# Last step of the silu of w and v split between ScalarE and GpSimd, and the squares of o moved on ScalarE, in a gated slot attention kernel

## The chip, the cores and the metric

The kernel runs on one core of a Trainium2 chip. Its time is the device time of one execution in microseconds (us). The kernel before took 2337.76 us, the median of three runs (2333.80 to 2338.34). A core has a matrix engine (TensorE, PE in the rows), an elementwise engine that also reads PSUM (VectorE, DVE), an activation engine (ScalarE, ACT), a third engine for elementwise work in SBUF (GpSimd, POOL), and SyncE (SP), which here only issues transfers. Each works through its own list of instructions in order and waits for the others by semaphores.

## The reference

Four sequences of 512 rows and 256 columns go through one layer of gated slot attention with 16 heads, and then through a small int8 feed-forward part. Cut to what matters:

```
q, k = short_conv(h @ Wq, cq), short_conv(h @ Wk, ck)     # 4 taps along time, then silu
v, w = short_conv(h @ Wv, cv), short_conv(h @ Ww, cv)
g    = log_sigmoid(h @ Wf1 @ Wf2);  beta = sigmoid(h @ Wb);  w = l2norm(w)
for each head, for each time t:
    Sk = Sk * exp(g_t) + k_t (beta_t w_t);   Sv = Sv * exp(g_t) + (beta_t w_t) v_t
    o_t = softmax(q_t Sk * SCALE) Sv
o = o * rsqrt(mean(o * o) + eps) * norm_w * sigmoid(h @ Wg1 @ Wg2 + bg2)
x = layernorm(x + o @ Wo);   x = layernorm(x + ffn(x))
```

silu(y) is y * sigmoid(y), and sigmoid(y) is (tanh(y/2) + 1) / 2. The kernel computes (tanh(y/2) + 1) * y; the factor of 2 is taken up elsewhere. So the last step of a silu is "plus one, then times y". The squares of o are what the mean of o * o is summed from.

## The kernel before, in words

The scan over time is rewritten by blocks that double: levels 0 to 6 inside a chunk of 128 rows, two more across the four chunks of a sequence. A unit of work is one head of one sequence; there are 64. The program is a pipeline of slots. In each slot four units are in the works: `u1` (projections, convolutions and silus of w, q and k; gates), `u2` (v; scores of keys and queries, solved down the levels into V_ps), `u3` (softmax, then mixing up the levels: W on GpSimd, mix_ps on TensorE, A2 on VectorE; outputs o), `u4` (norm and gate of o, output product, sum over heads in `acc`). There are 67 slots: the first four and the last three are written out, the others are a hardware loop over 15 heads with four slots in its body. 61 slots (number 3 to 63) have all four units.

Inside a slot each engine's order is written out by hand, in a row of steps `r` = 0 to 8, one for each level. What matters here:

- TensorE in step r: `level_scores(r)` adds into `V_ps` (L627, L649); `turn_U` transposes U (L618); at r = 2 it transposes v (L708, waits for `silu_done` of v), at r = 3 it transposes w (L708, waits for `silu_done` of w), at r = 4 it transposes oN (L708, waits for `vN_done`) and then makes the k projection; `mix_products(r + 1)` (L681) ends the step and waits for `W_step`. At r = 1 stands the q projection (L594). Ahead of step 0 stand the v and w projections, the turn of aN, the key-query products (L702), and one product for the gates (L1246), which waits for the three convolution taps of v.
- VectorE: the U growth of `u2` (L458, L466, L519), the taps of v and w (L473), then by step `descend(r)` (L560: multiplies V_ps), `mix` (L587), taps of q and k, `gates` (L509), `values` (L528: writes vN from the turned v), and others.
- GpSimd: four small instructions for the factor `rms` of the norm (L823 to L830), then for i = 0 to 6 in turn `grow_W(i)` (L311) and the masked copy `A_lev` (L840); `grow_W(i)` waits until TensorE has done `mix_products(i)`, and `mix_products(i + 1)` waits for it. After that the factor `fac` and the products that end the silus of q (L503, two instructions on 128x256) and k (L499 or L503).
- ScalarE: evacuations of PSUM, tanh (L355), the plus-one of q and k (L359), and at a slot's end the squares of oN (L985, four instructions with a sum each, which the reads of the accumulator follow).

At a head's first slot there is further work: ScalarE rounds the new weights (`w_hi`, L902) and GpSimd takes the rest (`w_lo`, L815).

For q and k the last step of silu is already split: ScalarE adds one, GpSimd multiplies. For w and v VectorE does both in one instruction form, twice for each (`silu_w` L483, `silu_v` L492). The lines that the change and the prediction touch:

```
nc.vector.scalar_tensor_tensor(dst, by_parity(th[:, 0, :], e), 1.0, by_parity(conv[:, 0, :], e), ALU.add, ALU.mult)   # L483
nc.scalar.activation(th[:, i % 2, :], th[:, i % 2, :], ACT.Copy, bias=1.0).then_inc(plus_done, 1)                       # L359
nc.gpsimd.tensor_tensor(w, w, block_tot(u3.par, lev, 0), ALU.mult).then_inc(W_step, 1)                                  # L311
```

Of the kernel before, what the change touches and what calls it, by code (L numbers as in the profile page):

```python
# [64 lines left out]
def wait(eng, sem, value):  # L65

    if not isinstance(value, int) or value > 0:
        eng.wait_ge(sem, value)


def build(nc, x, Wq, Wk, Wv, Ww, cq, ck, cv, Wf1, Wf2, Wb, Wg1, Wg2, bg2, norm_w, Wo,
# [14 lines left out]
    with ExitStack() as ctx:  # L86
        def sb(name, shape, dt=F32):
            return stacks[-1].enter_context(nc.sbuf_tensor(name, shape, dt))
# [77 lines left out]
        A2 = sb("A2", [P, C, P])  # L166
        oN = sb("oN", [P, T])

        ssqo = sb("ssqo", [P, 2, C])
        rms = sb("rms", [P, 2, C])  # L170
        tg = sb("tg", [P, T])
# [102 lines left out]
        def by_parity(ap, e):  # L274

            one = ap.rearrange("p (q e t) -> p q e t", e=2, t=P)[:, :, e, :]
            return bass.AP(one.tensor, one.offset + P - 1, [list(one.ap[0]), list(one.ap[1]), [-1, P]]) if e else one
# [24 lines left out]
        def grow_W(pool, u3, lev):  # L302

            w = after_odd(W[:, :], lev)
            if lev == 0:
                pool.wait_ge(aT_done, u3.count(1, 1))
                pool.wait_ge(decay_step, u3.count(8, 8))
            else:
                pool.wait_ge(W_step, u3.count(8, lev))
            pool.wait_ge(mix_ps_ready, u3.count(7, 1 + lev))  # L310
            nc.gpsimd.tensor_tensor(w, w, block_tot(u3.par, lev, 0), ALU.mult).then_inc(W_step, 1)  # L311
# [37 lines left out]
        def tanh(act, u, i):  # L349
            if i == 3:  # L350
                act.wait_ge(qk_done, u.count(3, 1))
            if i == 0:
                wait(act, qk_done, u.count(3, 0))
            act.wait_ge(conv_step, u.count(12, 3 * i + 3))
            nc.scalar.activation(th[:, i % 2, :], conv[:, CONV_BUF[i], :], ACT.Tanh, scale=0.5).then_inc(tanh_done, 1)  # L355
            if i in (1, 2):

                act.wait_ge(tanh_done, u.count(4, i + 1))
                nc.scalar.activation(th[:, i % 2, :], th[:, i % 2, :], ACT.Copy, bias=1.0).then_inc(plus_done, 1)  # L359

        def exp_scores(act, u3):

# [111 lines left out]
                                           ALU.mult, ALU.add).then_inc(conv_step, 1)  # L474


        def silu_w(dve, u):

            dve.wait_ge(tanh_done, u.count(4, 1))
            wait(dve, mix_ps_ready, u.count(7, 1 - 14))  # L480
            for e in range(2):
                dst = wT[:, u.par % 2, e * T // 2:(e + 1) * T // 2].rearrange("p (q t) -> p q t", q=2)
                nc.vector.scalar_tensor_tensor(dst, by_parity(th[:, 0, :], e), 1.0, by_parity(conv[:, 0, :], e),  # L483
                                               ALU.add, ALU.mult).then_inc(silu_done, 1)

        def silu_v(dve, u):

            dve.wait_ge(tanh_done, u.count(4, 4))
            wait(dve, vT_ps_ready, u.count(1, 0))
            for e in range(2):  # L490
                src = (x_.rearrange("p (q e t) -> p q e t", e=2, t=P)[:, :, e, :] for x_ in (th[:, 1, :], conv[:, 2, :]))
                nc.vector.scalar_tensor_tensor(by_parity(vT[:, :], e), next(src), 1.0, next(src), ALU.add, ALU.mult)\  # L492
                    .then_inc(silu_done, 1)

        def silu_qk(pool, u, i):
            pool.wait_ge(plus_done, u.count(2, i))
            wait(pool, A_ps_ready, u.count(4, 0))
            if i == 1:
                nc.gpsimd.tensor_tensor(qk[:, 0, :], th[:, 1, :], conv[:, 1, :], ALU.mult).then_inc(qk_done, 1)  # L499
                return  # L500
            for e in range(2):
                t_, c_ = (x_.rearrange("p (q e t) -> p q e t", e=2, t=P)[:, :, e, :] for x_ in (th[:, 0, :], conv[:, 0, :]))
                nc.gpsimd.tensor_tensor(by_parity(qk[:, 1, :], e), t_, c_, ALU.mult).then_inc(qk_done, 1)  # L503
# [275 lines left out]
        def _(pool):  # L779
# [30 lines left out]
            for s in slots(pool, H, B):  # L810
                u1, u2, u3, u4 = s.u1, s.u2, s.u3, s.u4
                if u1 and s.j == 0:

                    pool.wait_ge(high_done, 2 * u1.h + 1)
                    nc.gpsimd.tensor_tensor(w_lo[:, 0:3], w_raw[:, 0:3], w_hi[:, 0:3].bitcast(F32), ALU.subtract)\  # L815
                        .then_inc(low_done, 1)
                if u4:

                    r = rms[:, u4.par % 2, :]
                    z = Z[:, u4.par, :]  # L820
                    wait(pool, acc_done, u4.count(4, -4))
                    pool.wait_ge(a_done, u4.count(4, 4))
                    nc.gpsimd.tensor_tensor(r, z, z, ALU.mult).then_inc(rms_step, 1)  # L823
                    pool.wait_ge(rms_step, u4.count(4, 1))
                    nc.gpsimd.tensor_tensor(r, r, consts[:, 2, :], ALU.mult).then_inc(rms_step, 1)
                    pool.wait_ge(rms_step, u4.count(4, 2))
                    pool.wait_ge(osq_done, u4.count(4, 4))
                    nc.gpsimd.tensor_tensor(r, r, ssqo[:, u4.par % 2, :], ALU.add).then_inc(rms_step, 1)
                    pool.wait_ge(rms_step, u4.count(4, 3))
                    nc.gpsimd.tensor_tensor(r, r, consts[:, 1, :], ALU.pow).then_inc(rms_step, 1)  # L830
                for i in range(IN_CHUNK):
                    lev = IN_CHUNK - 1 - i
                    if u3:
                        grow_W(pool, u3, i)
                    if u2:
                        if i == 0:
                            wait(pool, V_ps_ready, u2.count(9, 0))
                            pool.wait_ge(A_done, u2.count(4, 4))
                        dst = A_lev[:, lev].rearrange("p c (n l) -> p c n l", l=1 << lev)
                        nc.gpsimd.tensor_tensor(dst, diag_after_odd(lev), mask_cols(lev), ALU.mult)\  # L840
                            .then_inc(Alev_done, 1)
                if u3:
                    grow_W_ends(pool, u3)
                if u1 and s.j == 0:
                    pool.wait_ge(high_done, 2 * u1.h + 2)
                    nc.gpsimd.tensor_tensor(w_lo[:, 3], w_raw[:, 3], w_hi[:, 3].bitcast(F32), ALU.subtract)\
                        .then_inc(low_done, 1)
                if u1:

                    f = fac[:, u1.par, :]  # L850
                    pool.wait_ge(wN_step, u1.count(4, 4))
                    nc.gpsimd.tensor_tensor(f, ssq[:, u1.par % 2, :], consts[:, 0, :], ALU.add).then_inc(fac_step, 1)
                    pool.wait_ge(fac_step, u1.count(3, 1))
                    nc.gpsimd.tensor_tensor(f, f, consts[:, 1, :], ALU.pow).then_inc(fac_step, 1)
                    silu_qk(pool, u1, 1)
                    pool.wait_ge(fac_step, u1.count(3, 2))
                    if s.n == 0 and s.edge:
                        pool.wait_ge(beta_step, 2 + NT)
                    bt = beta[:, u1.par * C:(u1.par + 1) * C, bass.ds(u1.h, 1)].rearrange("p c o -> p (c o)")
                    nc.gpsimd.tensor_tensor(f, f, bt, ALU.mult).then_inc(fac_step, 1)  # L860
                    silu_qk(pool, u1, 2)
# [15 lines left out]
        def _(act):  # L877
# [18 lines left out]
            for s in slots(act, H, B):  # L896
# [42 lines left out]
                for r in range(LEVELS):  # L939
                    if u2 and r in (0, 2, 4, 5):  # L940
                        evac_UT(act, u2, (2, 2, 3, 3, 4, 5)[r])
                    if u1 and r == 1:
                        tap(act, u1, 1)
                    if u1 and r == 3:
# [33 lines left out]
                    nc.scalar.activation(V[:, :], V_ps[:, :], ACT.Copy).then_inc(V_done, 1)  # L978
                if u1:
                    tanh(act, u1, 2)  # L980
                if u3:

                    act.wait_ge(oN_done, u3.count(1, 1))
                    for c in range(C):
                        nc.scalar.activation(unused_chunk(c), oN[:, c * P:(c + 1) * P], ACT.Square,  # L985
                                             accum_out=ssqo[:, u3.par % 2, c:c + 1]).then_inc(osq_done, 1)

            act.wait_ge(ffn["q_in"], 48)
            for i, dst in enumerate((wg_r, wu_r, wd_r)):
# [29 lines left out]
        def _(dve):  # L1019
# [23 lines left out]
            for s in slots(dve, H, B):  # L1043
# [33 lines left out]
                for r in range(1, LEVELS):  # L1077
# [3 lines left out]
                        mixable(dve, u3, r - 1)  # L1081
                    if u2 and r == 1 and u3:
                        mix(dve, 0)
                    if u2 and r == 1:
                        silu_v(dve, u2)
                    if u1 and r == 2:
                        silu_w(dve, u1)
                    if u1 and r == 3:
                        gates(dve, u1)
                    if u1 and r == 4:  # L1090
                        conv_tap(dve, u1, 1, 1)
                    if u1 and r in (6, 7):
# [2 lines left out]
                        gate_products(dve, u1, 1)  # L1095
                    if u3 and 1 < r < 8 or u3 and r == 1 and not u2:
                        mix(dve, r - 1)
                    if u1 and r == 3:
                        conv_tap(dve, u1, 1, 0)
                    if u2 and r == 4:  # L1100
                        values(dve, u2)
                    if u1 and r == 4:
# [280 lines left out]
```

## Time and profile before

| | |
|---|---|
| median of three runs | 2337.76 us |
| the profiled execution, its own time | 2341.29 us |
| its span | 2339.6 us |
| TensorE busy, VectorE busy | 2040.0 us (87%), 1966.1 us (84%) |
| ScalarE busy, GpSimd busy | 1208.3 us (52%), 1114.0 us (48%) |
| distance of one slot's start from the next, inside a head | 31.3 to 31.5 us for two of four; 32.4 to 33.8 for the head's first; 34.4 to 35.2 for the last |
| loop over heads and the slots around it | from about 50 to 2150 us of the span; the rest is setup and the feed-forward part |

"Busy" is the time in which an engine has an instruction under way; of a matmul the end is modelled. A slot's start is taken as the start of VectorE's `reduce_max` (L1055). The slot from 1141.22 to 1172.70 us is the one that the text follows: it is the third of a head, with all four units and TensorE at its full clock. The last slot of a head is longer because the loop turns behind it.

### The profile page before, as it was taken

How to read it: one execution, taken by the hardware profiler on the slowest of the kernel's cores; microseconds unless marked ns; L12 is line 12 of the kernel's file. 1: busy time of each engine (PE TensorE's matmuls, PEld its weight loads, DVE VectorE, ACT ScalarE, POOL GpSimd, SP SyncE). 2: the span in 40 equal slices, each digit the busy share in tenths (PEclk: the TensorE clock that was granted, in tenths of full speed). 3: DMA queues.
4: the chain of work that ended last, by engine and by line, in shares of the span. 5: the costliest groups of instructions: out<-in, count | busy, mean ns of one | idle time of the engine just before them, and what ended most of it. 6: DMA issues, size and time to landing. Idle time of an engine off the chain costs nothing.

```text
span 2339.6 us, 48157 instructions
## 1 busy us (share of the span) xinstructions
PE 2040.0 (87%) x12192; PEld 1652.6 (71%) x12192; DVE 1966.1 (84%) x4955; ACT 1208.3 (52%) x3359; POOL 1114.0 (48%) x1741
## 2 busy tenths in 40 slices
PE   7789899898989899898989899898989898997576
PEld 6577777677777777677777777677777677776465
DVE  1899889898989899898989899898989898995555
ACT  2455555555555556554555555555555555553322
POOL 4355545455444554445545454445545454544233
PEclk7899999999999999999999999999999999998688
DMA  2000000000000000000000000000000000000000
GB/s 56 1 11 5 10 4 10 7 6 11 5 12 5 10 4 13 5 8 10 5 12 5 12 5 9 5 10 7 5 13 5 12 5 10 4 5 1 16 18 18
DMA packets 41834, 21.82 MB, mean 9 GB/s; under 512 B 13744, under 2 KB 41520, under 8 KB 41520
## 3 DMA queue, kind: packets, MB, share of 16 engines
q1 hardware_dynamic: 41520, 18.10, 2.9%
q8 instruction: 141, 2.31, 0.4%
q14 instruction: 173, 1.42, 0.2%
HBM read 15.99 MB, written 2.10 MB: 8 GB/s over the span
## 4 chain that ended last, share of the span: by engine, by line
DVE 44%; issue 24%; PE 23%; POOL 3%; ACT 2%; DVEq 2%; DMA 1%; SPq 0%; POOLq 0%; ACTq 0%
DVE conv L473 12%; DVE U L458 5%; PE proj_ps L594 5%; DVE A L587 5%; DVE wT L466 4%; DVE tot L519 3%; DVE wT L483 3%; PE proj_ps L1246 3%; DVE V_ps L560 3%; DVE acc L540 2%; PE work_ps L708 2%; PE V_ps L649 2%; PE V_ps L627 2%; PE mix_ps L681 2%; ACT conv L346 2%
## 5 line engine op out<-in xcount | busy, mean ns | idle before, releaser
L473 DVE SCALAR_TENSOR_TENSOR conv<-proj_ps,coef,conv 128x511 f32<-128x511 f32 (+2 forms) x576 | 422.4, 733 | 64.1 <-ACT conv L346 59.5
L311 POOL TENSOR_TENSOR W<-W,tot 128x256 f32<-128x256 f32 x384 | 256.1, 667 | 368.7 <-PE mix_ps L681 363.1
L840 POOL TENSOR_TENSOR A_lev<-A,masks 128x256 f32<-128x256 f32 x448 | 332.9, 744 | 162.0 <-ACT A L375 162.0
L594 PE MATMUL proj_ps<-hT_hi,w_hi 128*128 128x512 f32 x512 | 238.5, 466 | 108.7 <-issue 47.7
L681 PE MATMUL mix_ps<-W,U 128*128 128x128 f32 x1792 | 309.4, 294 | 13.0 <-POOL W L311 6.3
L649 PE MATMUL V_ps<-A_lev,UT 128*128 128x128 f32 x1792 | 288.7, 284 | 31.7 <-DVE V_ps L560 31.6
L681 PEld LDWEIGHTS mix_ps<-W,U 128*128 128x128 f32 x1792 | 250.7, 191 | 59.9 <-POOL W L311 40.5
L649 PEld LDWEIGHTS V_ps<-A_lev,UT 128*128 128x128 f32 x1792 | 240.0, 191 | 61.0 <-issue 52.1
L587 DVE COPY_PREDICATED A<-masks,mix_ps 128x256 f32<-128x256 uint32 x448 | 269.1, 601 | 6.6 <-PE mix_ps L681 6.6
L390 ACT ACTIVATE UT<-tr_ps 128x512 f32<-128x512 f32 (+1 forms) x256 | 139.3, 544 | 172.8 <-PE tr_ps L618 170.7
L466 DVE TENSOR_TENSOR wT<-wT,tot 128x128 f32<-128x128 f32 x768 | 208.0, 313 | 14.8
L594 PE MATMUL proj_ps<-hT_lo,w_hi 128*128 128x512 f32 x512 | 213.2, 416 | 0.0
L594 PE MATMUL proj_ps<-hT_hi,w_lo 128*128 128x512 f32 x512 | 213.1, 416 | 0.0
L560 DVE TENSOR_TENSOR V_ps<-V_ps,tot 128x256 f32<-128x256 f32 x384 | 168.6, 439 | 52.7 <-PE V_ps L649 52.5
L594 PEld LDWEIGHTS proj_ps<-hT_hi,w_hi 128*128 128x128 f32 x512 | 102.7, 201 | 154.4 <-issue 132.0
L346 ACT ACTIVATE conv<-proj_ps,coef 128x512 f32<-128x512 f32 x192 | 131.2, 683 | 138.9 <-PE proj_ps L594 138.9
L503 POOL TENSOR_TENSOR qk<-th,conv 128x256 f32<-128x256 f32 x128 | 91.0, 732 | 234.1 <-ACT th L359 234.1
L375 ACT ACTIVATE A<-work_ps,fac 128x512 f32<-128x512 f32 (+3 forms) x256 | 128.2, 530 | 125.9 <-PE work_ps L702 125.7
L702 PE MATMUL work_ps<-qk 128*128 128x512 f32 (+3 forms) x512 | 178.2, 450 | 0.9 <-ACT A L375 0.9
L355 ACT ACTIVATE th<-conv 128x512 f32<-128x512 f32 x256 | 161.9, 632 | 26.6 <-DVE conv L473 24.7
L311 POOL TENSOR_TENSOR W<-W,gT 128x256 f32<-128x256 f32 x64 | 54.1, 845 | 236.0 <-PE mix_ps L681 236.0
L458 DVE COPY U<-wT 128x256 f32<-128x256 f32 x448 | 161.2, 360 | 2.3
(181 smaller groups left out, 4868.3 us busy)
## 6 DMA issues: line engine op xcount, KB each, us to landing
acc<-in_L_attn_hidden_states SPq DMA_DIRECT2D x1, 2048.0 KB, 8.4
w_raw<-in_L_attn_Ww SPq DMA_DIRECT2D x16, 128.0 KB, 3.0
w_raw<-in_L_attn_Wq SPq DMA_DIRECT2D x16, 128.0 KB, 2.2
w_raw<-in_L_attn_Wk SPq DMA_DIRECT2D x16, 128.0 KB, 2.3
w_raw<-in_L_attn_Wv SPq DMA_DIRECT2D x16, 128.0 KB, 2.1
wo_raw<-in_L_attn_Wo SPq DMA_DIRECT2D x16, 128.0 KB, 2.0
out_x<-acc SPq DMA_DIRECT2D x4, 512.0 KB, 2.9
wf_head<-in_L_attn_Wf SPq DMA_DIRECT2D x16, 64.0 KB, 1.9
```

The source lines that it names most:

```text
L311: nc.gpsimd.tensor_tensor(w, w, block_tot(u3.par, lev, 0), ALU.mult).then_inc(W_step, 1)
L346: nc.scalar.activation(conv[:, CONV_BUF[i], :], proj_ps[:, CONV_BANK[i], :], ACT.Copy, scale=filt(i, KW - 1)).then_inc(tap_done, 1)
L458: nc.vector.tensor_copy(Ulev(u, lev).rearrange("p (n e l) -> p n e l", e=2, l=L), merged(X, lev))\
L466: nc.vector.tensor_tensor(x_, x_, odd_tot(u.par, lev, e), ALU.mult).then_inc(U_step, 1)
L473: nc.vector.scalar_tensor_tensor(y_, proj_ps[:, CONV_BANK[i], 0:T - back], filt(i, KW - 1 - back), y_, ALU.mult, ALU.add).then_inc(conv_st ...
L560: nc.vector.tensor_tensor(v, v, block_tot(u2.par, lev, 0), ALU.mult).then_inc(V_step, 1)
L587: nc.vector.copy_predicated(dst, mask_cols(lev).bitcast(U32), mix_cols(lev % 2, lev)).then_inc(mix_done, 1)
L594: last = nc.tensor.matmul(dst, w[:, k, :], x_(k), start=(k == 0 and n == 0), stop=(k == KT - 1 and n == 2))
L649: last = nc.tensor.matmul(dst, UT[:, i % 2, at:at + P], A_lev[:, lev, 2 * p:2 * p + 2, :], start=False, stop=True, skip_group_check=True)
L681: last = nc.tensor.matmul(mix_ps[:, half, p * P:(p + 1) * P], Ulev(u3, lev)[:, p * P:(p + 1) * P], after_odd(W[:, p * T // 2:(p + 1) * T / ...
L702: nc.tensor.matmul(work_ps[:, A_BANK[c], c * P:T], qk[:, 1, c * P:(c + 1) * P], qk[:, 0, c * P:T], start=True, stop=True).then_inc(A_ps_re ...
L840: nc.gpsimd.tensor_tensor(dst, diag_after_odd(lev), mask_cols(lev), ALU.mult)\
```

## The change

1. `silu_w` and `silu_v` leave VectorE. ScalarE now adds one after every tanh (four instructions for a unit instead of two), and GpSimd multiplies: two products on 128x256 for w and two for v in every unit. `silu_v` stands on GpSimd behind `grow_W(0)`, ahead of the first A_lev copy; `silu_w` stands behind the second A_lev copy.
2. On GpSimd the four `rms` instructions move from the head of the slot to behind the third A_lev copy.
3. On ScalarE the squares of oN move from the slot's end to the next slot, behind the evacuation that follows step 0, and write to a tile of their own.
4. On VectorE, where the two silus stood in steps 1 and 2, `gates` moves up from step 3 to step 2, and the first q tap stands ahead of `mix` instead of behind it in step 3.

```diff
@@ ScalarE, tanh(act, u, i)
-            if i in (1, 2):
-                act.wait_ge(tanh_done, u.count(4, i + 1))
-                nc.scalar.activation(th[...], th[...], ACT.Copy, bias=1.0).then_inc(plus_done, 1)
+            act.wait_ge(tanh_done, u.count(4, i + 1))
+            nc.scalar.activation(th[:, i % 2, :], th[:, i % 2, :], ACT.Copy, bias=1.0).then_inc(plus_done, 1)
@@ silu_w (silu_v alike, with plus_done 4 and vT)
-        def silu_w(dve, u):
-            dve.wait_ge(tanh_done, u.count(4, 1))
+        def silu_w(pool, u):
+            pool.wait_ge(plus_done, u.count(4, 1))
...
-                nc.vector.scalar_tensor_tensor(dst, by_parity(th[:, 0, :], e), 1.0, by_parity(conv[:, 0, :], e),
-                                               ALU.add, ALU.mult).then_inc(silu_done, 1)
+                nc.gpsimd.tensor_tensor(dst, by_parity(th[:, 0, :], e), by_parity(conv[:, 0, :], e), ALU.mult)\
+                    .then_inc(silu_done, 1)
@@ GpSimd, the loop over i (grow_W, then A_lev)
+                    if u2 and i == 0:
+                        silu_v(pool, u2)
...
+                    if u1 and i == 1:
+                        silu_w(pool, u1)
+                    if u4 and i == 2:
...
+                        nc.gpsimd.tensor_tensor(r, r, consts[:, 1, :], ALU.pow).then_inc(rms_step, 1)
@@ ScalarE, steps r and the slot's end
+                    if u4 and r == 0:
+                        act.wait_ge(oN_done, u4.count(1, 1))
+                        for c in range(C):
+                            nc.scalar.activation(squares[:, c, :], oN[:, c * P:(c + 1) * P], ACT.Square,
+                                                 accum_out=ssqo[:, u4.par % 2, c:c + 1]).then_inc(osq_done, 1)
...
-                if u3:
-                    act.wait_ge(oN_done, u3.count(1, 1))
-                    for c in range(C):
-                        nc.scalar.activation(unused_chunk(c), oN[:, c * P:(c + 1) * P], ACT.Square,
@@ VectorE, steps r
-                    if u2 and r == 1:
-                        silu_v(dve, u2)
                     if u1 and r == 2:
-                        silu_w(dve, u1)
+                        gates(dve, u1)
                     if u1 and r == 3:
-                        gates(dve, u1)
+                        conv_tap(dve, u1, 1, 0)
```

GpSimd's list, the loop's body, from `grow_W(1)` to `grow_W(3)` of a slot. Before (the W lines are `grow_W`):

```order
L311 TENSOR_TENSOR W<-W,tot 128x128x2
L840 TENSOR_TENSOR A_lev<-A,masks 128x256
L311 TENSOR_TENSOR W<-W,tot 128x64x4
L840 TENSOR_TENSOR A_lev<-A,masks 128x256
L311 TENSOR_TENSOR W<-W,tot 128x32x8
```

The same place in the changed kernel:

```order
L312 TENSOR_TENSOR W<-W,tot 128x128x2
L827 TENSOR_TENSOR A_lev<-A,masks 128x256
L483 TENSOR_TENSOR wT<-th,conv 128x256 x2
L312 TENSOR_TENSOR W<-W,tot 128x64x4
L827 TENSOR_TENSOR A_lev<-A,masks 128x256
L837 TENSOR_TENSOR rms<-Z 128x4
L839 TENSOR_TENSOR rms<-rms,consts 128x4
L842 TENSOR_TENSOR rms<-rms,ssqo 128x4
L844 TENSOR_TENSOR rms<-rms,consts 128x4
L312 TENSOR_TENSOR W<-W,tot 128x32x8
```

The two products of w and the four rms instructions now stand between `grow_W(1)` and `grow_W(3)`; the register instructions between are left out in both pieces. The two products of v stand ahead of this piece, between `grow_W(0)` and the first A_lev copy.

ScalarE's list around the tanh of w (`th<-conv`) and the evacuation behind step 0 (`UT<-tr_ps`). Before:

```order
L937 ACTIVATE fexp<-proj_ps 128x512
L354 REGISTER_ALU
L355 ACTIVATE th<-conv 128x512
L380 REGISTER_ALU
L390 ACTIVATE UT<-tr_ps 128x512
L345 REGISTER_ALU
L346 ACTIVATE conv<-proj_ps,coef 128x512
```

The same place in the changed kernel:

```order
L940 ACTIVATE fexp<-proj_ps 128x512
L355 REGISTER_ALU
L356 ACTIVATE th<-conv 128x512
L358 REGISTER_ALU
L359 ACTIVATE th<-th 128x512
L380 REGISTER_ALU
L390 ACTIVATE UT<-tr_ps 128x512
L949 ACTIVATE squares,ssqo<-oN 128x128 x4
L346 REGISTER_ALU
L347 ACTIVATE conv<-proj_ps,coef 128x512
```

A plus-one and the four squares now stand between the tanh of w and the first tap of q.

## Rows read from the trace of the kernel before

**Rows 1.** Stretches: length, busy PE, PEld, DVE, ACT, POOL, TensorE's clock, transfers

```profile
1141.22:1172.70 31.48, 28.77 (x180) 23.36 (x179) 28.90 (x74) 17.42 (x51) 15.63 (x25) 1.00 0.03 7
```

**Rows 2.** Chain of waits in that slot: start us, length us, what

```profile
1149.89 1.13 PE proj_ps L1246 x2
...
1155.17 1.26 DVE wT L483 x2
```

**Rows 3.** Groups by line, VectorE: count, busy us, mean ns, idle before

```profile
L466 DVE TENSOR_TENSOR wT<-wT,tot 128x128 f32<-128x128 f32 x768 | 208.0, 313 | 14.8
...
L540 DVE SCALAR_TENSOR_TENSOR acc<-work_ps,rms,acc 128x256 f32<-128x256 f32 x256 | 110.3, 473 | 6.8 <-PE work_ps L1293 6.8
...
L492 DVE SCALAR_TENSOR_TENSOR vT<-th,conv 128x256 f32<-128x256 f32 x128 | 92.5, 761 | 0.0
```

**Rows 4.** Timeline, TensorE: start, length, instruction, idle before and releaser

```profile
1153.76 0.80 PE L681 MATMUL mix_ps<-W,U 128*128 128x128 f32 x4
...
1157.13 0.60 PE L708 MATMUL work_ps<-ident,vT 128*128 128x128 f32 x4
...
1157.56 0.63 PE L681 MATMUL mix_ps<-W,U 128*128 128x128 f32 x4
...
1158.99 0.72 PE L681 MATMUL mix_ps<-W,U 128*128 128x128 f32 x4
...
1159.55 0.67 PE L649 MATMUL V_ps<-A_lev,UT 128*128 128x128 f32 x4
...
1160.06 0.60 PE L618 MATMUL tr_ps<-ident,U 128*128 128x128 f32 x4
...
1161.10 0.63 PE L708 MATMUL work_ps<-ident,oN 128*128 128x128 f32 x4 [0.44 <-DVE vN L528]
```

**Rows 5.** Timeline, GpSimd, same slot

```profile
1151.78 0.64 POOL L840 TENSOR_TENSOR A_lev<-A,masks 128x256 f32<-128x256 f32 x1 [2.57 <-ACT A L375]
...
1152.97 0.74 POOL L311 TENSOR_TENSOR W<-W,tot 128x256 f32<-128x256 f32 x1 [0.54 <-PE mix_ps L681]
...
1155.31 0.85 POOL L840 TENSOR_TENSOR A_lev<-A,masks 128x256 f32<-128x256 f32 x1
...
1158.28 0.66 POOL L311 TENSOR_TENSOR W<-W,tot 128x256 f32<-128x256 f32 x1 [2.12 <-PE mix_ps L681]
```

**Rows 6.** Timeline, ScalarE: tanh of v, tanh and plus-one of k

```profile
1149.87 0.63 ACT L355 ACTIVATE th<-conv 128x512 f32<-128x512 f32 x1
...
1171.84 0.63 ACT L355 ACTIVATE th<-conv 128x512 f32<-128x512 f32 x1
...
1172.51 0.63 ACT L359 ACTIVATE th<-th 128x512 f32<-128x512 f32 x1
```

**Rows 7.** Timeline, GpSimd products of k beside VectorE

```profile
1173.21 1.42 POOL L503 TENSOR_TENSOR qk<-th,conv 128x256 f32<-128x256 f32 x2 [3.96 <-ACT th L359]
...
1173.31 0.72 DVE L519 TENSOR_TENSOR tot<-tot 128x64 f32<-128x64 f32 x1
```

**Rows 8.** Timeline, GpSimd: first and last of the four rms instructions

```profile
1174.60 0.25 POOL L823 TENSOR_TENSOR rms<-Z 128x4 f32<-128x4 f32 x1
...
1175.56 1.01 POOL L830 TENSOR_TENSOR rms<-rms,consts 128x4 f32<-128x4 f32 x1
```

**Rows 9.** Timeline, GpSimd, slot without u1 (no silu of w beside it)

```profile
2128.64 0.70 POOL L311 TENSOR_TENSOR W<-W,tot 128x256 f32<-128x256 f32 x1 [0.29 <-PE mix_ps L681]
2129.31 0.66 POOL L840 TENSOR_TENSOR A_lev<-A,masks 128x256 f32<-128x256 f32 x1
```

**Rows 10.** Timeline, ScalarE: first tap of q, and gate's tanh behind the squares

```profile
1156.00 0.69 ACT L346 ACTIVATE conv<-proj_ps,coef 128x512 f32<-128x512 f32 x1 [2.05 <-PE proj_ps L594]
...
1174.43 0.69 ACT L911 ACTIVATE tg<-proj_ps,gbias 128x512 f32<-128x512 f32 x1
```

**Rows 11.** Timeline behind a turn of the loop over heads

```profile
1208.00 1.90 POOL L815 TENSOR_TENSOR w_lo<-w_raw,w_hi 128x768 fp32r<-128x768 f32 x1 [1.82 <-ACT w_hi L902]
...
1208.25 2.00 DVE L466 TENSOR_TENSOR wT<-wT,tot 128x128 f32<-128x128 f32 x2
```

More of the change, by code:

```diff
@@ L167, in build @@
         oN = sb("oN", [P, T])
+        squares = sb("squares", [P, C, P])
         ssqo = sb("ssqo", [P, 2, C])
@@ L355, in tanh @@
             nc.scalar.activation(th[:, i % 2, :], conv[:, CONV_BUF[i], :], ACT.Tanh, scale=0.5).then_inc(tanh_done, 1)
-            if i in (1, 2):
-                act.wait_ge(tanh_done, u.count(4, i + 1))
-                nc.scalar.activation(th[:, i % 2, :], th[:, i % 2, :], ACT.Copy, bias=1.0).then_inc(plus_done, 1)
+            act.wait_ge(tanh_done, u.count(4, i + 1))
+            nc.scalar.activation(th[:, i % 2, :], th[:, i % 2, :], ACT.Copy, bias=1.0).then_inc(plus_done, 1)
         def exp_scores(act, u3):
@@ L474, in conv_tap, with silu_v @@
                                            ALU.mult, ALU.add).then_inc(conv_step, 1)
-        def silu_w(dve, u):
-            dve.wait_ge(tanh_done, u.count(4, 1))
-            wait(dve, mix_ps_ready, u.count(7, 1 - 14))
+        def silu_w(pool, u):
+            pool.wait_ge(plus_done, u.count(4, 1))
+            wait(pool, mix_ps_ready, u.count(7, 1 - 14))
             for e in range(2):
                 dst = wT[:, u.par % 2, e * T // 2:(e + 1) * T // 2].rearrange("p (q t) -> p q t", q=2)
-                nc.vector.scalar_tensor_tensor(dst, by_parity(th[:, 0, :], e), 1.0, by_parity(conv[:, 0, :], e),
-                                               ALU.add, ALU.mult).then_inc(silu_done, 1)
-        def silu_v(dve, u):
-            dve.wait_ge(tanh_done, u.count(4, 4))
-            wait(dve, vT_ps_ready, u.count(1, 0))
+                nc.gpsimd.tensor_tensor(dst, by_parity(th[:, 0, :], e), by_parity(conv[:, 0, :], e), ALU.mult)\
+                    .then_inc(silu_done, 1)
+        def silu_v(pool, u):
+            pool.wait_ge(plus_done, u.count(4, 4))
+            wait(pool, vT_ps_ready, u.count(1, 0))
             for e in range(2):
-                src = (x_.rearrange("p (q e t) -> p q e t", e=2, t=P)[:, :, e, :] for x_ in (th[:, 1, :], conv[:, 2, :]))
-                nc.vector.scalar_tensor_tensor(by_parity(vT[:, :], e), next(src), 1.0, next(src), ALU.add, ALU.mult)\
-                    .then_inc(silu_done, 1)
+                t_, c_ = (x_.rearrange("p (q e t) -> p q e t", e=2, t=P)[:, :, e, :] for x_ in (th[:, 1, :], conv[:, 2, :]))
+                nc.gpsimd.tensor_tensor(by_parity(vT[:, :], e), t_, c_, ALU.mult).then_inc(silu_done, 1)
         def silu_qk(pool, u, i):
-            pool.wait_ge(plus_done, u.count(2, i))
+            pool.wait_ge(plus_done, u.count(4, i + 1))
             wait(pool, A_ps_ready, u.count(4, 0))
@@ L816, in _ @@
                         .then_inc(low_done, 1)
[L817 to L830, printed above, removed]
                 for i in range(IN_CHUNK):
@@ L841, in _ @@
                             .then_inc(Alev_done, 1)
+                    if u1 and i == 1:
+                        silu_w(pool, u1)
+                    if u4 and i == 2:
+                        r = rms[:, u4.par % 2, :]
+                        z = Z[:, u4.par, :]
+                        wait(pool, acc_done, u4.count(4, -4))
+                        pool.wait_ge(a_done, u4.count(4, 4))
+                        nc.gpsimd.tensor_tensor(r, z, z, ALU.mult).then_inc(rms_step, 1)
+                        pool.wait_ge(rms_step, u4.count(4, 1))
+                        nc.gpsimd.tensor_tensor(r, r, consts[:, 2, :], ALU.mult).then_inc(rms_step, 1)
+                        pool.wait_ge(rms_step, u4.count(4, 2))
+                        pool.wait_ge(osq_done, u4.count(4, 4))
+                        nc.gpsimd.tensor_tensor(r, r, ssqo[:, u4.par % 2, :], ALU.add).then_inc(rms_step, 1)
+                        pool.wait_ge(rms_step, u4.count(4, 3))
+                        nc.gpsimd.tensor_tensor(r, r, consts[:, 1, :], ALU.pow).then_inc(rms_step, 1)
                 if u3:
@@ L980, in _ @@
                     tanh(act, u1, 2)
-                if u3:
-                    act.wait_ge(oN_done, u3.count(1, 1))
-                    for c in range(C):
-                        nc.scalar.activation(unused_chunk(c), oN[:, c * P:(c + 1) * P], ACT.Square,
-                                             accum_out=ssqo[:, u3.par % 2, c:c + 1]).then_inc(osq_done, 1)
             act.wait_ge(ffn["q_in"], 48)
@@ L1097, in _ @@
                         mix(dve, r - 1)
-                    if u1 and r == 3:
-                        conv_tap(dve, u1, 1, 0)
                     if u2 and r == 4:
```

## The prediction

> **What bounds the kernel now.** I read the busy times first. In the slot that I follow TensorE is busy 28.77 of 31.48 us and VectorE 28.90, GpSimd only 15.63, with TensorE at its full clock [rows 1]. Two engines are full at once, so taking work from one of them need not shorten the slot; what counts is which waits for which, place by place. The chain of waits comes next. It runs over VectorE from the slot's start to the three taps of v, then over the gate product on TensorE at 1149.89 and what TensorE has queued behind it, then over VectorE again through both silus, of which w's is 1.26 us at 1155.17, up to vN [rows 2]. At 1161.10 it goes over to TensorE: the turn of oN waited 0.44 us for vN [rows 4]. From there to the slot's end everything hangs on TensorE's place in its list: k projection, mix and level products, outputs, and the turn of V, which releases the next slot's maximum.
>
> The timeline says how much room there is. From the mix product at 1153.76 to the turn of U at 1160.06 the rows of TensorE show no wait for VectorE [rows 4]: projection, level products, turns and mix products follow each other. A turn of four blocks holds up its list for 0.43 us (1157.13 to 1157.56), so behind the turn of U at 1160.06 the turn of oN could have started at 1160.49. It started at 1161.10 [rows 4]. That is 0.6 us: all that VectorE can give back here, however much work it loses.
>
> **Part by part.** What leaves VectorE: in each slot two instructions of 761 ns for v [rows 3] and a pair of 1.26 us for w [rows 2], 2.8 us together. All of it stands ahead of vN, none behind. So of these 2.8 us at most 0.6 can reach the end, times 61 full slots 37 us. The rest becomes idle time of VectorE in front of level products that come no earlier.
>
> Does TensorE keep its own times? That is GpSimd's matter, and here I follow its list, with the times of the followed slot.
> (a) The tanh of v starts at 1149.87. A plus-one starts 0.67 after its tanh and takes 0.63 (1171.84, 1172.51), and GpSimd starts 0.07 behind its end (1173.14 to 1173.21) [rows 6, 7]: the products of v start at 1149.87 + 0.67 + 0.63 + 0.07 = 1151.24. GpSimd has nothing else then; it waited 2.57 us there before [rows 5].
> (b) A pair of products took 1.42 us for k, with VectorE's two-input work beside it [rows 7]. Alone, an A_lev copy of the same size takes 0.64 to 0.66 [rows 5, 9]. Bounds 1.28 and 1.42; I take 1.30: 1152.54.
> (c) First A_lev copy, 0.64 [rows 5]: 1153.18. grow_W(1) starts at 1153.20 instead of 1152.97 and takes 0.74, and the mix product follows 0.05 behind its end (1153.71, 1153.76) [rows 4, 5]: 1153.99. TensorE's whole list behind it slips by 0.23.
> (d) GpSimd starts the next instruction 0.03 ahead of an end (2128.64 + 0.70 and 2129.31) [rows 9], here at 1153.91. Second A_lev copy, 0.66, as in a slot without a silu on VectorE beside it, not 0.85 [rows 5, 9]: 1154.57. The products of w, 1.30, and 0.15 for `gates`, which VectorE now runs at this time (between 0 and the length of a copy, 0.66): 1156.02. grow_W(2) 0.67 from start to start, third A_lev copy 0.66 [rows 9]: 1157.35.
> (e) The rms block, from 1174.60 to 1175.56 + 1.01, is 1.97 us, half of it the power on 128x4 [rows 8]: 1159.32. Before, GpSimd stood idle for 2.12 us ahead of grow_W(3) [rows 5]; that hole is now filled twice, by the products and by rms.
> (f) grow_W(3) could start at 1158.28 + 0.23 = 1158.51 but starts at 1159.32. It takes 0.66 [rows 5], and the mix product comes 0.05 behind: 1160.03 instead of 1158.99, 1.04 late.
> (g) Behind it on TensorE: level products 0.56 later, turn of U 0.51 later, turn of oN 0.43 later [rows 4]: 1161.53 instead of 1161.10. The 0.6 of room is used up, and 0.43 us are lost.
> (h) vN is not what is late: it hangs on the level products of step 3, which slip with TensorE by 0.23, so it comes between 1161.0 and 1161.3.
> From there the list behind is the same, so the slot grows by 0.43 us. Bounds of this term: if rms hid entirely, vN and the 0.23 of (c) would leave 0 to 0.2. With 1.42 for each pair, 0.66 for `gates` and 0.85 for two copies it is 0.43 + 0.24 + 0.51 + 0.38 = 1.6. With vN early and GpSimd on time at every level, half the room, -0.3.
>
> Squares. They stand between the plus-one's end, 1173.14, and the gate's tanh at 1174.43 [rows 6, 10], 1.29 us. Taken away, the gate's tanh, the exponentials, the w projection and the turn of aN come up to 1.29 earlier, and none of it is on the chain: VectorE is at the U growth and the taps of v until 1149.89, and the gate product waits for these taps [rows 2]. Price 0. In their new place ScalarE waited 2.05 us for the q projection [rows 10]; 1.29 of squares and 0.63 of plus-one fit just in, price 0. Without that cover the first q tap would be late, but VectorE has about 2 us of new idle time around it.
>
> Turns of the loop. ScalarE's last work of a head now ends 1.29 us earlier. `w_lo` on GpSimd waited 1.82 us for ScalarE's `w_hi`, and VectorE's pair of wT products is stretched to 2.00 us beside it [rows 11], where two take 2 x 0.313 [rows 3]. If `w_hi` comes earlier, VectorE is free earlier: 0 to 1.29 us for each of 15 turns. I take 0.3, nearer to 0, because VectorE has a turn of its own to wait for: -4.5 us. Start and end: the first slots have no slack on the way tanh, plus-one, product: +1.
>
> The trace shows instructions of VectorE with two SBUF inputs held up by GpSimd, as these wT products [rows 3, 11]. The SBUF — State Buffer page of the Trainium skill (section "SBUF: two separate sides") has it as a rule: both take one port pair in turn, each for a whole instruction. By that rule the A_lev copies at 0.85 are silus' victims and get their 0.66 back, and `gates` can hold up the products of w; the sum above has both from rows, and without the 0.19 for each of two copies it would be 0.38 higher for a slot.
>
> Sum, against the profiled execution (2341.29 us, span 2339.6): 61 x 0.43 = +26.2, -4.5, +1 = +22.7. That execution is 3.5 us above the median, so the median to expect is 2337.8 + 22.7, about 2360 us.
>
> **Rivals.** B, GpSimd is late but hidden: rms and products cost TensorE less than its room, 0 to 0.2 a slot: 2334 to 2350. For it: the 0.6 is measured. Against: GpSimd's idle 2.12 us do not hold 1.30 + 1.97.
> C, faster: vN comes when TensorE is ready, and rms ends by 1158.5. Half the room is used, -0.3 a slot: 2337.8 - 18.3 - 4.5 = 2315. For it: the chain names VectorE here. Against: it needs GpSimd 0.8 us quicker than (a) to (e).
> D, a large gain: TensorE's rows are modelled at their ends; if its list can be run closer than they show, half of the 2.8 us comes back: 2337.8 - 61 x 1.4 = 2252. Against: no row from 1157.13 to 1160.06 shows idle time before it.
> E, clearly slower: GpSimd's product needs twice what VectorE needs without neighbours, 2 x 0.473 [rows 3] = 0.95, a pair 1.9. Then rms ends 1.2 later and each slot loses 1.6: 2337.8 + 98 = 2436. It decides once a pair takes over 1.5. The GPSIMD Engine Reference of the Trainium skill ("Engine selection") gives this factor of about 2 for two-input work. The trace speaks against it at this size, with 1.42 for a pair.
>
> **How the numbers follow.** Forecast (0.3 to 0.7 us a slot, 2350 to 2378) 0.52; B 0.20; C 0.14; D 0.06; E 0.08. About 0.2%, 4.7 us, is what can be told from no change. Slower: 0.52 + 0.07 of B + 0.08 = 0.67; same: 0.11 of B; faster: C, D and 0.02 of B = 0.22. The range leaves out D and E and a part of C: 2320 to 2384.
>
> **What would show it.** Right: full slots of 31.7 to 32.0 us; GpSimd no longer idle ahead of grow_W(3), and the mix products behind it waiting about 1 us for W; the turn of oN without a wait for vN; VectorE idle about 3 us more; A_lev copies at 0.66 instead of 0.85. Wrong: grow_W(3) still waiting for TensorE; the turn of oN still waiting for vN; or a first part of the slot, up to the gate product, of another length than 8.67 us, which I take as unchanged.

## The result, and the profile after

The changed kernel took 2394.0 us (median of four runs, 2391.7 to 2396.2), the kernel before 2336.5 beside it: a ratio of 1.0247, 95% interval 1.0229 to 1.0265, 57.5 us slower. The direction was forecast, 2360 us was not far enough, and the range (2320 to 2384) was too low. The profiled execution has a span of 2392.3 us, 52.7 more than before.

The page of the changed kernel, engines (busy us, share, instructions) and the chain of waits by engine:

```profile
PE 2046.8 (86%) x12192; PEld 1663.2 (70%) x12192; DVE 1855.9 (78%) x4699; ACT 1281.7 (54%) x3487; POOL 1265.0 (53%) x1997
...
issue 32%; PE 29%; POOL 20%; DVE 13%; ACT 4%; POOLq 1%; DVEq 1%; DMA 0%; SPq 0%; ACTq 0%
```

VectorE lost 110 us of busy time. Its share of the chain fell from 44% to 13%, and GpSimd's rose from 3% to 20%. VectorE was relieved of work, and GpSimd and TensorE became the chain.

What the forecast did not have shows in two slots, the second and the third of one head (columns as in [rows 1]; the last row is a stretch inside the first of them):

```profile
1131.68:1165.15 33.47, 30.09 (x181) 24.57 (x180) 27.16 (x69) 18.70 (x53) 18.06 (x29) 0.95 0.01 2
1165.15:1197.35 32.20, 28.63 (x180) 23.25 (x179) 27.46 (x70) 18.59 (x53) 17.97 (x29) 1.00 0.02 7
...
1143.00:1144.00 1.00, 1.00 (x4) 0.81 (x3) 0.10 (x1) 0.88 (x3) 1.00 (x2) 0.50 0.00 0
```

Slots inside a head come in two lengths now. Before, the second slots of all 15 heads were 31.28 us in the mean and the third 31.48, each within 0.02. Now they are 32.0 and 32.2 (0.7 more) or 33.5 and 33.7 (2.2 more), and what tells them apart is TensorE's granted clock: 1.00 in the short one, 0.50 (1.2 instead of 2.4 GHz) for about three us in the long one.

The start of both, timeline of the changed kernel (the rows from 1140.82 and 1142.88 are of the long slot; L626 is the level products of step 0; the last two rows are of the slot behind):

```profile
1171.14 0.84 POOL L312 TENSOR_TENSOR W<-W,gT 128x256 f32<-128x256 f32 x1 [4.10 <-PE mix_ps L680]
...
1171.27 0.79 DVE L453 TENSOR_SCALAR U_top<-wT,tot 128x128 f32<-128x128 f32 x1
...
1174.34 1.12 PE L1245 MATMUL proj_ps<-f1T,wf_head 128*128 128x512 f32 x2 [1.79 <-DVE conv L473]
...
1140.82 1.20 PE L1245 MATMUL proj_ps<-f1T,wf_head 128*128 128x512 f32 x2 [1.79 <-DVE conv L473]
...
1175.85 1.03 PE L626 MATMUL V_ps<-A,UT_top 128*128 128x256 f32 x4
...
1142.88 1.91 PE L626 MATMUL V_ps<-A,UT_top 128*128 128x256 f32 x4
...
1203.53 0.29 DVE L453 TENSOR_SCALAR U_top<-wT,tot 128x128 f32<-128x128 f32 x1
...
1203.64 0.88 POOL L312 TENSOR_TENSOR W<-W,gT 128x256 f32<-128x256 f32 x1 [4.34 <-PE mix_ps L680]
```

Two things are new. grow_W(0), GpSimd's product W<-W,gT, starts 0.13 us ahead of VectorE's U_top, and U_top takes 0.79 us instead of 0.29. That is so in the second and third slot of every head, 30 in all (0.07 to 0.14 us ahead, 0.78 to 0.84 long), and in all 30 U_top ends 0.08 us behind the end of grow_W(0). In a head's last slot U_top starts 0.11 us ahead of grow_W(0) instead (the last two rows), and takes 0.29. And TensorE waits 1.79 us instead of 0.74 for the taps of v ahead of the gate product. In one slot the level products behind that wait take 1.03 us as before, in the other 1.91.

The middle of the short slot, GpSimd and TensorE, which answers to [rows 4] and [rows 5]:

```profile
1175.69 1.42 POOL L492 TENSOR_TENSOR vT<-th,conv 128x256 f32<-128x256 f32 x2 [3.71 <-ACT th L359]
...
1178.36 0.63 POOL L827 TENSOR_TENSOR A_lev<-A,masks 128x256 f32<-128x256 f32 x1
...
1178.45 0.80 PE L680 MATMUL mix_ps<-W,U 128*128 128x128 f32 x4 [0.23 <-POOL W L312]
...
1178.95 1.61 POOL L483 TENSOR_TENSOR wT<-th,conv 128x256 f32<-128x256 f32 x2
...
1181.81 0.20 POOL L837 TENSOR_TENSOR rms<-Z 128x4 f32<-128x4 f32 x1
...
1183.62 0.66 POOL L312 TENSOR_TENSOR W<-W,tot 128x256 f32<-128x256 f32 x1
...
1184.34 0.72 PE L680 MATMUL mix_ps<-W,U 128*128 128x128 f32 x4 [0.57 <-POOL W L312]
...
1185.77 0.60 PE L707 MATMUL work_ps<-ident,oN 128*128 128x128 f32 x4
```

grow_W(3) no longer waits for TensorE; the mix product behind it waits 0.57 us for W, and the turn of oN follows without a wait for vN. All this was forecast, the wait for W as about 1 us. With the start of the gate product as zero (1149.89 before, 1174.34 here), the mix product comes at 10.00 instead of 9.10 us and the turn of oN at 11.43 instead of 11.21.

### The profile page after: what moved, and what is told of

Its sections match the earlier page's. It is cut to its first block, busy times and chain, and to the rows that moved or that the text cites. A ratio compares the mean times of both kernels' runs of the same rounds, so it can differ in the third digit from the quotient of the medians.

```text
span 2392.3 us, 48345 instructions
## 1 busy us (share of the span) xinstructions
PE 2046.8 (86%) x12192; PEld 1663.2 (70%) x12192; DVE 1855.9 (78%) x4699; ACT 1281.7 (54%) x3487; POOL 1265.0 (53%) x1997
## 4 chain that ended last, share of the span: by engine, by line
issue 32%; PE 29%; POOL 20%; DVE 13%; ACT 4%; POOLq 1%; DVEq 1%; DMA 0%; SPq 0%; ACTq 0%
PE proj_ps L593 10%; POOL W L312 6%; PE V_ps L648 4%; DVE conv L473 4%; POOL A_lev L827 3%; PE mix_ps L680 3%; PE work_ps L707 3%; POOL wT L483 3%; POOL vT L492 3%; DVE U L458 2%; POOL fused_lo L873 2%; PE work_ps L693 2%; ACT conv L347 2%; PE tr_ps L617 2%; DVE wT L466 2%
## 5 line engine op out<-in xcount | busy, mean ns | idle before, releaser
L680 PEld LDWEIGHTS mix_ps<-W,U 128*128 128x128 f32 x1792 | 256.8, 195 | 120.6 <-POOL W L312 96.0
L827 POOL TENSOR_TENSOR A_lev<-A,masks 128x256 f32<-128x256 f32 x448 | 311.2, 695 | 0.0
L593 PE MATMUL proj_ps<-hT_hi,w_hi 128*128 128x512 f32 x512 | 232.9, 455 | 65.4 <-issue 47.7
L492 POOL TENSOR_TENSOR vT<-th,conv 128x256 f32<-128x256 f32 x128 | 90.5, 728 | 205.0 <-ACT th L359 205.0
```

What stands on the lines that cost most here:

```text
L492: nc.gpsimd.tensor_tensor(by_parity(vT[:, :], e), t_, c_, ALU.mult).then_inc(silu_done, 1)
L593: last = nc.tensor.matmul(dst, w[:, k, :], x_(k), start=(k == 0 and n == 0), stop=(k == KT - 1 and n == 2))
L680: last = nc.tensor.matmul(mix_ps[:, half, p * P:(p + 1) * P], Ulev(u3, lev)[:, p * P:(p + 1) * P], after_odd(W[:, p * T // 2:(p + 1) * T / ...
```

## The experiments

Every kernel was timed beside the kernel before on the same chip; the kernel before took 2335.6 to 2336.5 us in the three rounds, and each ratio goes by its own round. Slot lengths are means over the 15 second and 15 third slots of heads of the profiled execution.

| kernel | median us | ratio (95%) | second, third slot | U_top ns |
|---|---|---|---|---|
| before | 2335.8 | 1 | 31.28, 31.48 | 286 |
| changed | 2394.0 | 1.0247 (1.0229 to 1.0265) | 33.07, 32.79, mixed | 530 (0.78 to 0.84 us in 30 of 64) |
| silus_only | 2351.9 | 1.0073 (1.0056 to 1.0090) | 31.31, 31.54 | 286 |
| squares_back | 2360.2 | 1.0107 (1.0090 to 1.0124) | 31.46, 31.69 | 287 |
| moves_only | 2413.9 | 1.0309 (1.0256 to 1.0361) | 33.00, 33.68, mixed | 532 |
| filled | 2383.3 | 1.0211 (1.0194 to 1.0228) | 31.99, 32.19 | 530 |
| w_behind_utop | 2380.3 | 1.0186 (1.0169 to 1.0203) | 31.57, 32.89, mixed | 286 |
| filled_w_behind | 2360.7 | 1.0112 (1.0095 to 1.0129) | 31.45, 31.69 | 287 |
| late_products | 2328.3 | 0.9968 (0.9957 to 0.9980) | 31.09, 31.30 | 287 |
| late_products_values | 2309.6 | 0.9886 (0.9869 to 0.9902) | 30.79, 31.02 | 287 |

**squares_back**, the squares of oN back at the slot's end:

```diff
-                    if u4 and r == 0:
-                        act.wait_ge(oN_done, u4.count(1, 1))
-                        for c in range(C): ... ACT.Square ... ssqo[:, u4.par % 2, c:c + 1]
+                if u3:      # behind tanh(act, u1, 2), the slot's last step
+                    act.wait_ge(oN_done, u3.count(1, 1))
+                    for c in range(C): ... ACT.Square ... ssqo[:, u3.par % 2, c:c + 1]
```

> The changed kernel with the squares of oN back at the slot's end on ScalarE (still into their own tile); products and rms block as changed. Theory S (start of the slot): the squares' move makes softmax and grow_W(0) 1.3 us earlier, grow_W(0) then holds up VectorE's U_top (0.79 us instead of 0.29, 0.5 us a slot), and TensorE waits 1.8 instead of 0.5 us ahead of the gate product, after which its clock is half in about a third of the slots (1.47 us each). With the squares back both go: only the queue on GpSimd is left, 0.2 us a slot, 2336 + 61 x 0.2 = 2349 us, no slot of 33.5 us. Theory Q (all of it is GpSimd's queue of products and rms): nothing changes, 2390 us or more.

33.8 us of the 57.5 went, and with them every long slot. The slots inside heads are 0.2 us over before, as theory S has it; theory Q falls. The median, 2360.2, is above S's 2349, since slots at a head's turn are longer too (below). The waits that the change made longer stood at 0.74 us before, not at 0.5 as written ahead of the run (0.5 is the last slots'). The start of a slot in its timeline, where grow_W(0) comes a microsecond behind U_top and TensorE waits 0.73 us for the taps:

```profile
1155.28 0.29 DVE L453 TENSOR_SCALAR U_top<-wT,tot 128x128 f32<-128x128 f32 x1
...
1156.33 0.85 POOL L312 TENSOR_TENSOR W<-W,gT 128x256 f32<-128x256 f32 x1 [5.28 <-PE mix_ps L680]
...
1157.84 1.13 PE L1245 MATMUL proj_ps<-f1T,wf_head 128*128 128x512 f32 x2 [0.73 <-DVE conv L473]
```

**moves_only**, the other half: squares and rms moved as in the change, silus on VectorE. (The two plus-ones, `gates` and the first q tap are back in their old places too.)

```diff
-                    if u2 and i == 0:
-                        silu_v(pool, u2)        # and silu_w alike, in the GpSimd loop
+                    if u2 and r == 1:
+                        silu_v(dve, u2)         # and silu_w at r == 2, in the VectorE loop, as before
```

> Silus of w and v back on VectorE as before; only the squares and the rms block moved as in the change. Theory S: the cost is here: 0.5 us a slot at U_top and the halved clock in some slots, 2370 to 2390 us. Theory Q: GpSimd's idle 2.12 us ahead of grow_W(3) hold the rms block's 1.8, no loss, 2334 to 2342 us.

78 us slower than before, more than the whole change, and above the expected 2370 to 2390; its four runs lie far apart, 2391.7 to 2417.0. So the moves are the cost, and the part of the change that the forecast counted on GpSimd's queue is the small one. More of its second and third slots are long, 11 and 15 of 15, and in the profiled execution they carry 59 us of the excess; first slots of heads carry 19.5 (34.05 us in the mean instead of 32.75), which the theory did not have. The four second slots at full clock are 31.81 to 31.84 us, 0.5 over before, which is U_top's 0.5: the rms block alone costs no more than 0.1 there.

**filled**, the changed kernel with TensorE kept busy in its wait:

```diff
+                if u1 and u2 and u3 and u4:
+                    for _ in range(11):
+                        nc.tensor.transpose(mix_ps[:, 1, T - P:T], ident[:, :], ident[:, :])
                 if u1:
                     pe.wait_ge(head_f, 16 * (u1.h + 1))
```

> The changed kernel, and in full slots TensorE turns a constant block 11 times ahead of the gate product (into columns that nobody reads; 1.2 us), in its wait of 1.8 us. Theory S: the clock stays full there, slots of 33.5 us become 32.2; about 20 slots inside heads by 1.47 us, 2394 - 29 = 2365 us, U_top stays at 0.79. If the halved clock has another cause than TensorE's wait: no change or slightly slower, 2394 to 2400 us.

No second or third slot is long any more, all 30 are 31.98 to 32.22 us, though TensorE does more work. In the changed kernel 17 of them were, by 1.47 us each, 25 us. The time fell by 10.8 us only, not by the expected 29, since the first slots of heads grew from 33.13 to 33.93 us in the mean, 12 us. There TensorE waited 0.5 us in the mean ahead of the gate product and now waits not at all: the turns are in its way, and the gate product starts 1.4 us later (11.26 us behind the slot's start instead of 9.84). That the wait ahead of the gate product is what the halved clock follows, inside heads, is shown. At the heads' turns it is not gone: a stretch at half clock reaches into 14 of the 15 last slots instead of 6, at about the same length of these slots (34.83 and 34.77 us). U_top is untouched. A second slot of this kernel, then its gate product and the products behind it:

```profile
1128.08:1160.08 32.00, 29.63 (x192) 24.41 (x191) 27.32 (x69) 18.54 (x53) 17.98 (x29) 1.00 0.01 2
```

```profile
1137.21 1.13 PE L1248 MATMUL proj_ps<-f1T,wf_head 128*128 128x512 f32 x2 [0.59 <-DVE conv L473]
...
1138.72 1.03 PE L626 MATMUL V_ps<-A,UT_top 128*128 128x256 f32 x4
```

**w_behind_utop** and **filled_w_behind**, the collision taken away alone and with the filling (9 turns):

```diff
                 pool.wait_ge(decay_step, u3.count(8, 8))
+                if u2:
+                    pool.wait_ge(U_step, u2.count(22, 22))       # U_top
```

> The changed kernel, with grow_W(0) on GpSimd made to wait also for VectorE's U_top. Theory S1 (GpSimd's product holds the port that U_top needs): U_top back from 0.79 to 0.29 us, full-clock slots inside heads 31.5 and 31.7 instead of 32.0 and 32.2, 61 x 0.5 = 30 us less; the wait of TensorE ahead of the gate product stays at 1.8 us, so slots with a halved clock stay. 2350 to 2368 us. Rival (U_top is late for another reason, such as the copy in front of it): 2394 us.

> The same with 9 turns of a constant block on TensorE in the wait ahead of the gate product. Theory S: both costs of the squares' move are gone, the slots are those of squares_back (31.5 and 31.7), none inside a head at 33.5; 2349 to 2362 us. If the two causes are not the whole cost of the move: over 2365 us.

VectorE's U_top in w_behind_utop and in the changed kernel (groups by line):

```profile
L455 DVE TENSOR_SCALAR U_top<-wT,tot 128x128 f32<-128x128 f32 x64 | 18.3, 286 | 7.9
```

```profile
L453 DVE TENSOR_SCALAR U_top<-wT,tot 128x128 f32<-128x128 f32 x64 | 33.9, 530 | 7.8
```

U_top is back at its old length in all slots when GpSimd's product stands behind it, and slots with a full clock are 0.5 us shorter (31.5 and 31.7). The gain is 13.7 us, less than the 26 to 44 expected: I had counted 61 collisions, and there were 30, which is 15 us; in the changed kernel TensorE also stood 0.41 us for U_top ahead of its turn, here it does not, and still of long slots 13 remain, 12 third ones at 33.2 and a second one at 32.8, and first slots grew from 33.13 to 33.48 us. With both edits the kernel is at 2360.7 (four runs, 2354.9 to 2365.5), the same as squares_back to 0.5 us, and its second and third slots are the same to 0.01. So inside heads the two causes are the whole price of the squares' move. Alone they gave 10.8 and 13.7, together 33.3. The difference lies in the first slots: 33.27 us in the mean instead of the 33.93 of filled, with the gate product 0.65 us later than in the changed kernel, not 1.4. U_top was at 0.29 us in the first slots of all these kernels, and this run has 9 turns where filled has 11, so what makes the first slots differ is open.

**silus_only**, rms and squares where they were, only products and plus-ones moved (with `gates` and the first q tap as in the change):

```diff
-                    if u4 and i == 2:            # rms behind the third A_lev copy
+                if u4:                           # rms at the head of GpSimd's slot, as before
-                    if u4 and r == 0:            # squares behind step 0
+                if u3:                           # squares at the slot's end, as before
```

> Only the products of w and v on GpSimd and the two plus-ones on ScalarE; squares and rms block where they were before. Theory S: the first mix product is 0.2 us late, vN no later, 0 to 0.1 us a slot, 2334 to 2345 us. My prediction's step (e) (rms is what makes GpSimd late at grow_W(3), the products alone fit): the same. Theory Q with products as the cost: 2355 us or more.

Inside heads 0.03 to 0.06 us longer, as expected: the two plus-ones and four products of a slot cost next to nothing there, and bring nothing. The difference of 0.15 us to squares_back is the rms block in the hole ahead of grow_W(3), the only edit between the two. Products alone cost 0.06 us at most and the rms block alone no more than 0.1 (moves_only), both together 0.2: the hole takes one of them, not both. The median is outside the expected 2334 to 2345, by slots that are not inside a head: the first slots are 33.25 us in the mean instead of 32.75, the last 34.93 instead of 34.67.

**late_products** and **late_products_values**, the products of v behind grow_W(1), those of w behind grow_W(2), rms behind the fifth A_lev copy, squares at the slot's end; in the second also vN ahead of the tap:

```diff
-                    if u2 and i == 0:
+                    if u2 and i == 1:
                         silu_v(pool, u2)         # now right behind grow_W(pool, u3, i)
-                    if u1 and i == 1:
+                    if u1 and i == 2:
                         silu_w(pool, u1)
-                    if u4 and i == 2:
+                    if u4 and i == 4:            # rms
...
+                    if u2 and r == 4:            # late_products_values only
+                        values(dve, u2)
                     if u1 and r == 4:
                         conv_tap(dve, u1, 1, 1)
```

> Squares at the slot's end; on GpSimd the products of v stand behind grow_W(1), those of w behind grow_W(2), the rms block behind the fifth A_lev copy, where GpSimd waited 1.8 us. Theory (TensorE waits for each grow_W that is pushed back, and has 0.6 us of room at the turn of oN): no grow_W is late by more than 0.1, vN comes with the level products of step 3; slots inside heads 31.0 to 31.3 and 31.2 to 31.5, 2315 to 2340 us. Rival (room at the turn of oN was only apparent, VectorE's lost work gives nothing back): 31.3 and 31.5, 2336 to 2350 us.

> The same, and VectorE writes vN right behind descend of step 4, ahead of a q tap and a mix. Theory: the turn of oN no longer waits for vN, the whole 0.6 us of room comes back in each slot: 30.8 and 31.0 us inside heads, 2336 - 61 x 0.5 = 2305, range 2295 to 2325 us. Rival: the q tap that is later now takes the place of vN (tanh of q, mix), 2330 us or more.

Both beat both kernels: 7.5 us and 26.2 us under before, and both came out as expected, slots included. Timeline of late_products_values, GpSimd, TensorE and VectorE's vN:

```profile
1131.73 1.12 PE L1245 MATMUL proj_ps<-f1T,wf_head 128*128 128x512 f32 x2 [0.74 <-DVE conv L473]
...
1134.81 0.74 POOL L312 TENSOR_TENSOR W<-W,tot 128x256 f32<-128x256 f32 x1 [0.54 <-PE mix_ps L680]
...
1135.51 1.61 POOL L492 TENSOR_TENSOR vT<-th,conv 128x256 f32<-128x256 f32 x2
...
1138.35 1.42 POOL L483 TENSOR_TENSOR wT<-th,conv 128x256 f32<-128x256 f32 x2
...
1140.34 0.68 POOL L312 TENSOR_TENSOR W<-W,tot 128x256 f32<-128x256 f32 x1
...
1140.87 0.68 DVE L527 TENSOR_TENSOR vN<-work_ps,fac 128x512 f32<-128x512 f32 x1
...
1142.50 0.60 PE L707 MATMUL work_ps<-ident,oN 128*128 128x128 f32 x4
...
1143.17 0.20 POOL L837 TENSOR_TENSOR rms<-Z 128x4 f32<-128x4 f32 x1
```

grow_W(1) waits 0.54 us for TensorE again, as before the change, and rms stands where GpSimd otherwise waits. vN ends at 1141.55 and the turn of oN comes at 1142.50 without a wait: 10.77 us behind the gate product's start (1131.73) instead of 11.21, and the slots are 0.49 and 0.46 us shorter. That is most of the room of 0.6 us; grow_W(3) is 0.22 us late there (8.61 us behind the gate product instead of 8.39), which may be what takes the rest, but no run shows it.

## Why the prediction was wrong

**The step that failed is "Squares ... Price 0".** It saw that the gate's tanh, the exponentials and the turn of aN would come 1.29 us earlier, and that VectorE's U growth and taps set the end there all the same. It did not ask what the earlier work starts and what then stands empty. grow_W(0) came earlier too, on top of U_top, which is on VectorE's chain: 30 slots by 0.5 us, 15 us. And TensorE, still bound to the taps, had its wait grow from 0.74 us to 1.79, after which its clock was halved in 17 of the 30 second and third slots: 25 us. squares_back, filled and w_behind_utop show both. A first part of other length was named as what would make the forecast wrong, and it was so: 9.19 us from the slot's start to the gate product (1165.15 to 1174.34) instead of 8.67. The 15 and 25 us and GpSimd's 0.2 us in the same 30 slots make 46 of the 52.7 us between the profiled executions; the first slots of heads add 5.7 us and the last 1.5, and what causes act in those was not taken apart.

**What leaves VectorE, and the 0.6 us of room.** Right in what counts: in silus_only the silus are gone from each slot and the slot is not shorter, and where the place is cleared on GpSimd and vN pulled ahead, 0.5 us come back and no more. The 2.8 us are too high as a saving. They add up records that overlap their neighbours, and `gates` itself grew (0.61 us in the slot above, where an A_lev copy on GpSimd had started 0.30 us before it, instead of 0.43). VectorE's busy time fell by 1.9 us in a like slot of squares_back (28.90 to 26.97), and its idle time grew by 2.1, not by about 3.

**(a) to (c), the products of v.** Right: the mix product came 0.24 us late (forecast 0.23). The product pair took 1.42 us, the upper bound and not the 1.30 taken, but the instructions behind start a little before its end, and grow_W(1) came as forecast, 3.32 us behind the gate product. A_lev at 0.63 to 0.66 instead of 0.82 and 0.85: right.

**(d) to (g), w's products, rms and grow_W(3).** The mechanism held; the term was mis-sized. The mix product came 0.90 late, not 1.04, since the rms block takes 1.81 us there instead of 1.97. From it to the turn of oN 1.43 us passed, not 1.50. 0.22 us was left, not 0.43, the small difference of two larger terms; squares_back has 0.2 a slot. That the median of squares_back is the forecast 2360 us is chance, its excess comes in good part from the turns.

**(h), vN.** Right, no wait for it.

**Turns of the loop.** Wrong: forecast -4.5 us; nothing of a gain shows. The first slots of heads went from 32.75 us in the mean to 33.53 in squares_back and 33.25 in silus_only, over 15 heads 12 and 8 us of the 24.7 and 16.3 by which their medians are above before. In every kernel most of these slots have a stretch at half clock around the turn; in squares_back those where it begins 1.0 to 1.6 us behind the slot's start and lasts 6.8 us are 34.4 to 34.8 us, those without one 32.5 to 32.7. Why it falls later in some kernels than in others is open.

**Rivals.** E's mechanism (GpSimd at twice VectorE's time, a pair at 1.9) did not occur: a pair took 1.42 to 1.61. The pair of w is over the 1.5 that the prediction gave as the sign for E, and still grow_W(3) came earlier than forecast, so the sign was set too low. B describes the GpSimd part alone. No rival had the clock or U_top. The rule on the port pair was weighed for the silus and not for grow_W(0), although the same change moved grow_W(0).

## What to carry to other kernels

Work that is pulled off a waiting engine's list early moves everything that it released: write down what starts earlier, beside which instruction of another engine it now runs, and how long TensorE will then stand before the wait that does not move. Where two engines are full, price a transfer of work by the room at the one place where one waits for the other; here that was 0.6 us of 2.8. A third engine's queue is best filled in its holes, behind and not ahead of the instruction that others wait for: the same products and rms block cost 0.2 us a slot in one order (squares_back) and freed 0.2 in another (late_products), 0.5 with vN pulled ahead.

## What the runs showed of the hardware

In the changed kernel a wait of 1.79 us of TensorE was followed by about three us at 1.2 GHz in 17 second and third slots, from 0.4 to 1.2 us behind the start of the gate product, and not in 13 others of the same content; with 0.74 us of wait, or with the wait filled by 9 or 11 turns, none of them had it. A VectorE instruction of 0.29 us with a single SBUF tensor (and a factor for each partition) took 0.79 where a GpSimd product had started 0.13 us before it, ending 0.08 us behind that product, and 0.29 where it started 0.11 us before the product: GpSimd's product, when first, keeps it out. The other way round the runs show little: grow_W(0) took 0.87 to 0.88 us with U_top ahead of it, 0.84 otherwise. The SBUF — State Buffer page of the Trainium skill (section "SBUF: two separate sides") says that whichever starts first has the shared ports for the whole instruction, in both directions, and names two-port modes and two SBUF inputs as what collides; U_top fits it only as the former, which the trace does not show by itself.
